# A macaron block in FP4 emulation: magnitudes in PSUM, quantisation in place, two-slot scores, and the low part of turned h by a subtracting matmul

### Which function is being tuned?

```python
def ffn(x):                      # weights 704x256, 704x256, 256x704
    gate = fp4_linear(x, w_gate)
    y = fp4_linear(x, w_up)
    return fp4_linear(silu(gate) * y, w_down)

def fp4_quant_dequant(x):        # blocks of 16 along the last dimension
    scale = max(max(abs(xb)) / 6, 1e-12)
    xn = xb / scale
    return GRID[searchsorted(MID, abs(xn))] * sign(xn) * scale   # GRID 0 .5 1 1.5 2 3 4 6

x = x + 0.5 * ffn(layernorm(x))
x = x + attention(layernorm(x))  # causal, 16 heads of 16, q = k = v
x = x + 0.5 * ffn(layernorm(x))
```

### What does the change do?

- Magnitudes are fp32 in a PSUM bank of their own (`mags`) instead of bf16 in SBUF; x is quantised two tiles at a time, h and the weights in halves, in place (`xb`, `hb` with three buffers, `w_src`).
- x_den moves to GpSimd; the separate scales of h and of the weights go, the sign now comes with the rounding, and `NUDGE` is taken out again in later factors.
- Turned h takes `turn_a` and `turn_b` together; its low part is made by a matmul with the negated identity into the same banks (`h_sub`) and a copy on ScalarE (`h_lo`). `down` uses 64 rows in its last piece and three matmuls in each.
- y is added to x by one VectorE instruction from PSUM (`add_y`).
- A group of four heads has one turned copy in two slots; the score is two matmuls of 32 and 16 rows for each head. The last two key tiles share one exponential.
- x turned, y and the attention output share the bank `near`. The four order tables are new: attention starts before the last h tiles of the first feed-forward are turned.

```diff
         duo = [ctx.enter_context(nc.psum_tensor(f"duo{i}", [P, 2, 512], F32)) for i in range(2)]
-        turn_a, turn_b, attn_o, attn_t = (
-            ctx.enter_context(nc.psum_tensor(n, [P, 512], F32))[:, :] for n in ("turn_a", "turn_b", "attn_o", "attn_t"))
-        h_bank = [turn_a, turn_b]
-        x_bank = turn_b[:, 0:D]
-        y_bank = turn_a[:, 0:D]
-        q_bank = [attn_t, turn_b]
+        turn = ctx.enter_context(nc.psum_tensor("turn", [P, 2, 512], F32))
+        turn_a, turn_b = turn[:, 0, :], turn[:, 1, :]
+        h_bank = turn[:, :, :].rearrange("p b n -> p (b n)")[:, 0:NI * P]
+        near = ctx.enter_context(nc.psum_tensor("near", [P, 512], F32))[:, :]
+        mags = ctx.enter_context(nc.psum_tensor("mags", [P, 512], F32))[:, :]
+        x_bank = near[:, 0:D]
+        y_bank = near[:, 0:D]
+        attn_o = near
+        q_bank = turn_b
+        o_bank = turn_a
 
...
+            mags_free = []
+
+            def take_mags(until, count):
+                if mags_free:
+                    act.wait_ge(*mags_free.pop())
+                mags_free.append((until, count))
+
...
+            def x_mags(j):
+                act.wait_ge(q["x_norm"], j + 1)
+                take_mags(q["x_code"], j + 1)
+                act.activation(mags[:, 0:2 * D], pair(xb, j), ACT.Abs, scale=MAGIC).then_inc(q["x_mag"], 1)
 
...
+            def h_mags(n):
+                act.wait_ge(q["h_norm"], n // 2 + 1)
+                take_mags(q["h_code"], n + 1)
+                act.activation(mags[:, 0:HALF], h_half(n), ACT.Abs, scale=MAGIC).then_inc(q["h_mag"], 1)
+
+            def h_hi(i):
+                act.wait_ge(q["h_turned"], i + 1)
                 at_least(act, q["y"], i - 1)
-                if r == 0:
-                    act.activation(hT_hi[:, i % 2, 0:HK, :], hk_pieces(h_bank[r]), ACT.Copy).then_inc(q["hT_hi"], 1)
-                else:
-                    act.activation(hT_hi[:, i % 2, 4, :], h_bank[r][:, 0:P], ACT.Copy)
-                    act.activation(hT_hi[0:IR, i % 2, 5, :], h_bank[r][0:IR, P:2 * P], ACT.Copy).then_inc(q["hT_hi"], 1)
-
-            def y_half(i):
-                act.wait_ge(q["y"], i + 1)
-                at_least(act, q["x_added"], i - 1)
-                act.activation(y_sb[:, i % 2, :], y_bank, ACT.Copy, scale=0.5).then_inc(q["y_read"], 1)
-
-            def q_hi(m):
-                act.wait_ge(at["q_turned"], m + 1)
-                at_least(act, at["q_parts"], m - 1)
-                act.activation(qT_hi[:, m % 2, :], q_bank[m % 2], ACT.Copy).then_inc(at["q_hi"], 1)
+                act.activation(hT_hi[:, i % 2, :, :], pieces(h_bank, NI), ACT.Copy).then_inc(q["hT_hi"], 1)
+
+            def h_lo(i):
+                act.wait_ge(q["h_sub"], i + 1)
+                act.activation(hT_lo[:, i % 2, :, :], pieces(h_bank, NI), ACT.Copy).then_inc(q["hT_lo"], 1)
+
...
+            def turn_h(i):
                 pe.wait_ge(q["h_quant"], i + 1)
-                wait_free(bank)
-                free_at[bank] = (q["hT_lo"], n + 1)
-                first, last = ((0, HK), (HK, NI))[r]
-                for k in range(first, last):
-                    rows = P if k < NI - 1 else IR
-                    mm = pe.transpose(h_bank[r][0:rows, (k - first) * P:(k - first + 1) * P],
-                                      h_q[:, i % 2, k * P:k * P + rows], ident[:, :])
+                for bank in ("turn_a", "turn_b"):
+                    wait_free(bank)
+                    free_at[bank] = (q["hT_lo"], i + 1)
+                h = hb[:, i % HBUF, :]
+                for k in range(NI):
+                    r = P if k < NI - 1 else IR
+                    mm = pe.matmul(h_bank[0:r, k * P:(k + 1) * P], h[:, k * P:k * P + r], ident[:, :],
+                                   start=(k % HK == 0), stop=False, is_transpose=True, skip_group_check=True)
                 mm.then_inc(q["h_turned"], 1)
+
+            def h_sub(i):
+
+                pe.wait_ge(q["hT_hi"], i + 1)
+                hi = hT_hi[:, i % 2]
+                pe.matmul(pieces(turn_a, HK), neg_ident[:, :], hi[:, 0:HK, :], start=False, stop=True,
+                          skip_group_check=True)
+                pe.matmul(turn_b[:, 0:P], neg_ident[:, :], hi[:, HK, :], start=False, stop=False, skip_group_check=True)
+                pe.matmul(turn_b[0:IR, P:2 * P], neg_ident[0:IR, 0:IR], hi[0:IR, HK + 1, :], start=False, stop=True,
+                          skip_group_check=True).then_inc(q["h_sub"], 1)
 
             def down(i):
                 if i == 0:
-                    pe.wait_ge(wsem["cleared"], 3)
                     pe.wait_ge(wsem["lo"], 2 * W)
-                pe.wait_ge(q["hT_lo"], 2 * i + 2)
-                wait_free("turn_a")
-                free_at["turn_a"] = (q["y_read"], i + 1)
+                pe.wait_ge(q["hT_lo"], i + 1)
+                wait_free("near")
+                free_at["near"] = (q["x_added"], i + 1)
                 hi, lo = hT_hi[:, i % 2], hT_lo[:, i % 2]
                 for k in range(NI):
-                    pe.matmul(y_bank, hi[:, k, :], dn_hi[:, k, :], start=(k == 0), stop=False)
-                    mm = pe.matmul(y_bank, hi[:, k, :], dn_lo[:, k, :], start=False, stop=(k == NI - 1))
-                    if k < NI - 1:
-                        pe.matmul(y_bank, lo[:, k, :], dn_hi[:, k, :], start=False, stop=False)
+                    r = P if k < NI - 1 else IR
+                    pe.matmul(y_bank, hi[0:r, k, :], dn_hi[0:r, k, :], start=(k == 0), stop=False)
+                    pe.matmul(y_bank, hi[0:r, k, :], dn_lo[0:r, k, :], start=False, stop=False)
+                    mm = pe.matmul(y_bank, lo[0:r, k, :], dn_hi[0:r, k, :], start=False, stop=(k == NI - 1))
                 mm.then_inc(q["y"], 1)
 
...
-                for hh in range(2):
-                    rows = slice(SLOTS * HD * hh, SLOTS * HD * hh + 3 * HD)
-                    mm = pe.matmul(duo[which][:, hh, 0:S - kt * P], keyT[rows, G % 2, hp, kt * P:(kt + 1) * P],
-                                   queryT[rows, G % 2, hp, kt * P:S], start=True, stop=True)
...
+                G, r = divmod(n, SC)
+                hp = r % 2
+                pe.wait_ge(at["q_parts"], G + 1)
+                for bank in range(2):
+                    wait_free(("duo", hp, bank))
+                    free_at["duo", hp, bank] = (at["probs"], n + 1)
+                for kt, to, width in score_parts(n):
+                    keys, queries = slice(kt * P, (kt + 1) * P), slice(kt * P, S)
+                    for hh in range(2):
+                        rows = slice(32 * (2 * hp + hh), 32 * (2 * hp + hh) + 32)
+                        pe.matmul(duo[hp][:, hh, to:to + width], qA[rows, G % 2, keys], qB[rows, G % 2, queries],
+                                  start=True, stop=False)
+                    for hh in range(2):
+                        rows = slice(32 * (2 * hp + hh), 32 * (2 * hp + hh) + HD)
+                        mm = pe.matmul(duo[hp][:, hh, to:to + width], qB[rows, G % 2, keys], qA[rows, G % 2, queries],
+                                       start=False, stop=True)
+                mm.then_inc(at["scores"], 1)
+
...
+            def x_grid_y(j):
+                dve.wait_ge(q["x_mag"], j + 1)
+                dve.scalar_tensor_tensor(out=pair(xb, j), in0=mags[:, 0:2 * D], scalar=1.5 * MAGIC, in1=pair(xb, j),
+                                         op0=ALU.max, op1=ALU.add).then_inc(q["x_y"], 1)
+
+            def x_grid_code(j):
+                dve.wait_ge(q["x_y"], j + 1)
+                dve.scalar_tensor_tensor(out=pair(xb, j), in0=mags[:, 0:2 * D], scalar=1.5 * MAGIC, in1=pair(xb, j),
+                                         op0=ALU.max, op1=ALU.subtract).then_inc(q["x_code"], 1)
 
...
-            def h_lo(n):
-                i, r = divmod(n, 2)
-                p = i % 2
-                dve.wait_ge(q["hT_hi"], n + 1)
-                if r == 0:
-                    dve.tensor_tensor(hT_lo[:, p, 0:HK, :], hk_pieces(h_bank[r]), hT_hi[:, p, 0:HK, :].bitcast(F32),
-                                      ALU.subtract).then_inc(q["hT_lo"], 1)
-                else:
-
-                    dve.tensor_tensor(hT_lo[:, p, 4, :], h_bank[r][:, 0:P], hT_hi[:, p, 4, :].bitcast(F32), ALU.subtract)
-                    dve.tensor_tensor(hT_hi[IR:P, p, 5, :], h_bank[r][0:IR, P:2 * P], hT_hi[0:IR, p, 5, :].bitcast(F32),
-                                      ALU.subtract).then_inc(q["hT_lo"], 1)
+            def h_grid_y(n):
+                dve.wait_ge(q["h_mag"], n + 1)
+                dve.scalar_tensor_tensor(out=h_half(n), in0=mags[:, 0:HALF], scalar=1.5 * MAGIC, in1=h_half(n),
+                                         op0=ALU.max, op1=ALU.subtract).then_inc(q["h_y"], 1)
+
+            def h_grid_code(n):
+                dve.wait_ge(q["h_y"], n + 1)
+                dve.scalar_tensor_tensor(out=h_half(n), in0=mags[:, 0:HALF], scalar=1.5 * MAGIC, in1=h_half(n),
```

(109 more changed lines are left out.)

480 lines of the change are left out of this document (218 added, 262 removed).

### Where does the old version spend its time?

One profiled execution on the slowest core, in us unless ns is written; L12 is line 12 of the kernel. 1 busy time (PEld: TensorE's weight loads), 2 busy tenths in 40 slices (PEclk: granted clock), 3 DMA queues, 4 the chain that ended last, 5 costly groups with the idle time before them and its releaser, 6 DMA issues. The chain is left out here.

```text
span 270.1 us, 4177 instructions; the slowest of 8 cores (267.3 to 270.1 us)
## 1 busy us (share of the span) xinstructions
PE 198.3 (73%) x1314; PEld 155.3 (57%) x1314; DVE 204.9 (76%) x411; ACT 133.6 (49%) x281; POOL 172.4 (64%) x227
## 2 busy tenths in 40 slices
PE   0004597765988986678898997979973988966765
PEld 0002367664987985565444443438972888965654
DVE  3669988899798999767767569883987799894410
ACT  2215375356345343239986888984443434341210
POOL 4499998989459567603644447793498686495411
PEclk9999999995999998879999999999996899997777
DMA  6910000000000000000000000000000000010010
GB/s 145 273 58 0 0 1 1 2 1 0 0 2 0 1 0 2 0 0 4 0 2 0 2 0 2 4 0 2 0 0 2 1 19 19 4 39 0 19 41 19
DMA packets 4021, 4.52 MB, mean 17 GB/s; under 512 B 288, under 2 KB 3744, under 8 KB 4000
## 3 DMA queue, kind: packets, MB, share of 16 engines
q1 hardware_dynamic: 4000, 4.26, 5.5%
HBM read 3.21 MB, written 1.05 MB: 16 GB/s over the span
## 5 line engine op out<-in xcount | busy, mean ns | idle before, releaser
L648 PE MATMUL duo<-gu_hi,xT_hi 128*128 128x352 f32 x128 | 44.3, 347 | 4.5 <-DVE h L816 4.5
L566 ACT ACTIVATE area<-duo 128x1024 f32<-128x1024 f32 (+3 forms) x64 | 42.6, 708 | 9.1 <-PE duo L708 9.0
L649 PE MATMUL duo<-gu_lo,xT_hi 128*128 128x352 f32 x128 | 41.9, 329 | 0.0
L677 PE MATMUL turn_a<-dn_hi,hT_hi 128*128 128x256 f32 x96 | 32.5, 338 | 10.2 <-DVE hT_lo L849 5.2
L461 POOL TENSOR_SCALAR_AFFINE_SELECT area<-area 128x512 f32<-128x512 f32 x32 | 21.1, 665 | 18.2 <-ACT area L566 18.2
L445 POOL TENSOR_TENSOR h_q<-h_code,h_ns 128x704 f32<-128x704 bf16 x16 | 24.1, 1506 | 13.4 <-DVE h_code L841 13.4
L651 PE MATMUL duo<-gu_hi,xT_lo 128*128 128x352 f32 x128 | 31.4, 327 | 0.0
L678 PE MATMUL turn_a<-dn_lo,hT_hi 128*128 128x256 f32 x96 | 31.0, 323 | 0.0
L677 PEld LDWEIGHTS turn_a<-dn_hi,hT_hi 128*128 128x128 f32 x96 | 22.3, 232 | 13.2 <-DVE hT_lo L849 6.4
L648 PEld LDWEIGHTS duo<-gu_hi,xT_hi 128*128 128x128 f32 x128 | 24.9, 195 | 5.9 <-issue 5.6
L450 POOL TENSOR_TENSOR x<-x,y_sb 128x256 f32<-128x256 f32 x16 | 14.3, 898 | 21.7 <-ACT y_sb L553 21.7
(11 more groups left out here) (131 smaller groups left out, 511.1 us busy)
## 6 DMA issues: line engine op xcount, KB each, us to landing
x<-in_L_attn_x SPq DMA_DIRECT2D x2, 512.0 KB, 8.3
out<-x SPq DMA_DIRECT2D x8, 128.0 KB, 1.7
area<-in_L_ffn_w_down SPq DMA_DIRECT2D x2, 352.0 KB, 7.8
area<-in_L_ffn_w_gate SPq DMA_DIRECT2D x1, 384.0 KB, 3.2
area<-in_L_ffn_w_up SPq DMA_DIRECT2D x1, 384.0 KB, 6.4
area<-in_L_ffn_w_gate SPq DMA_DIRECT2D x1, 256.0 KB, 7.3
area<-in_L_ffn_w_up SPq DMA_DIRECT2D x1, 256.0 KB, 7.9
area<-in_L_ffn_w_gate SPq DMA_DIRECT2D x1, 64.0 KB, 8.7
```

The costliest lines, as they stand in the source:

```text
L566: act.activation(prob[kt][:, 2 * hp:2 * hp + 2, :], duo[DUO_OF["score", n]][:, :, 0:S - kt * P], ACT.Exp, scale=float(HD) ** -0.5).then_in ...
L648: pe.matmul(o, hi[:, k, :], gu_hi[:, k, col:col + HALF], start=(k == 0), stop=False)
L649: pe.matmul(o, hi[:, k, :], gu_lo[:, k, col:col + HALF], start=False, stop=False)
L677: pe.matmul(y_bank, hi[:, k, :], dn_hi[:, k, :], start=(k == 0), stop=False)
```

### How fast was the old version?

| | |
|---|---|
| time, median of 3 runs | 273.83 us (272.06 to 274.17) |
| the profiled execution, slowest core: span | 270.1 us |
| TensorE (PE) busy | 198.3 us, 73% |
| VectorE (DVE) busy | 204.9 us, 76% |
| ScalarE (ACT) busy | 133.6 us, 49% |
| GpSimd (POOL) busy | 172.4 us, 64% |
| mean granted TensorE clock of the cores | 0.936 to 0.948 |
| TensorE waiting for the first weights | 20.6 us |

### Faster or slower?

Change in run time: -9.2%.

The kernel after took 249.12 us in the median of 4 runs (246.84 to 249.56), beside 273.08 us (272.06 to 274.17) for the kernel before: a ratio of 0.9077, 95% interval 0.9002 to 0.9153. It is 24 us faster by the medians and 25 us by the ratio. 260 us was forecast, with a range of 244 to 274.

What follows compares the result with a forecast made beforehand. VectorE was taken to bound the feed-forward stages and TensorE attention. 38 us less from TensorE's idle time and 24 us more work on it summed to -14 us, so 260 us, range 244 to 274.

Steps and rivals of the forecast that it cites:

- TensorE's added work: On TensorE, full in attention: score matmuls, subtracting matmuls and down's last low product, less half the query turns; about 24 us more.
- VectorE would fall from 205 to about 150 us: VectorE over the whole kernel: h subtraction gone, fewer key and query parts and x steps; about 150 us instead of 205.
- TensorE's idle time behind the start would fall from 50 to 10 to 15 us: TensorE after the first 25 us, nearly all in feed-forward: of about 50 us idle, all but 10 to 15 us goes.
- the sum of -14: Whole kernel: -38 us and +24 us on TensorE give -14 us, so 260 us.
- The scores were taken as at least 19 us: Attention, TensorE: four matmuls per score instead of two, 128 more at 0.15 to 0.25 us each, 19 us at least.
- The subtracting matmuls: TensorE: subtracting matmuls for h and the last low product of down together add about 10 us.
- half of the query turns: TensorE: half of the query turns goes, about 5 us less.
- ScalarE would stay level: ScalarE: stays about level, since h_lo takes the place of q_hi and y_half.
- The new order would let the last h tiles be filled with attention: End of first feed-forward: attention starts while the last h tiles are open, helping cut TensorE's idle time; no separate size.
- The strongest case against: Serial score matmuls, single magnitudes bank and shared bank hold up TensorE: 24 us added, only 18 saved, 280 us; slower 0.15.

### Why was the prediction right in direction and short in size?

The main cause of the 24 us is the one that was forecast: VectorE had held TensorE in the feed-forward stages, and it was relieved. With VectorE's instructions in the kernel before merely made narrower, its order and all else kept, the time fell by 20 us to 253.74; with 61 us of idle work put on VectorE in the kernel after, it rose by 46 us to 295.12. Both runs also moved GpSimd's busy time in the same sense, by 10 and by 14 us, and both changed the length of each tile's chain along with VectorE's load; which of these TensorE felt most is not separated. Around this cause stand three other amounts, each measured: work on TensorE that was added and costs about 21 us, an overlap of stages that gives 16 us, and a weight stage that is 7 us shorter.

The forecast was 260 us, from 38 us less idle time of TensorE and 24 us more work on it. On core 2 the span fell by 27.6 us: 34.4 us less idle time, 10.2 us more work, and 3.4 us less before the first matmul. So the direction and the relief were right, and the term that was mis-sized is TensorE's added work.

The table gives the stages, from the starts of the first gate-and-up matmul of each feed-forward in the timelines. The time at the lower clock is twice the span times what the mean clock of that core lacks to 1; idle is TensorE's, behind its first matmul.

| kernel (core) | first product | from there to the second feed-forward | second feed-forward to the end | span | idle | lower clock |
|---|---|---|---|---|---|---|
| before (2) | 39.5 | 143.8 | 86.8 | 270.1 | 51.2 | 35 |
| after (2) | 32.4 | 135.1 | 75.0 | 242.5 | 16.8 | 17 |
| before, VectorE narrower (2) | 40.0 | 136.3 | 74.1 | 250.4 | 40.3 | 14 |
| before, h's low part by matmul and copy (2) | 39.3 | 153.1 | 86.9 | 279.3 | 45.9 | 38 |
| after, 61 us more on VectorE (2) | 32.8 | 159.0 | 97.9 | 289.7 | 46.0 | 54 |
| after, attention apart (2) | 32.2 | 147.4 | 75.2 | 254.8 | 27.2 | 28 |
| after, h's low part on VectorE (7) | 32.6 | 131.7 | 70.5 | 234.8 | 19.6 | 14 |
| after, one score pass (0) | 31.9 | 123.6 | 75.0 | 230.5 | 19.4 | 3 |

Two of these starts in the timelines, of before and of after:

```profile
183.31 0.43 PE L648 MATMUL duo<-gu_hi,xT_hi 128*128 128x352 f32 x1
```
```profile
167.54 0.43 PE L644 MATMUL duo<-gu_hi,xT_hi 128*128 128x352 f32 x1
```

Point by point:

- VectorE would fall from 205 to about 150 us. It fell to 153. Right.
- TensorE's idle time behind the start would fall from 50 to 10 to 15 us. It fell from 51.2 to 16.8, 2 us outside the figure. The reasons given, VectorE's relief and attention started early, hold but are not all of it. The narrower VectorE in the kernel before takes 11 of the 34 us (to 40.3), the early start of attention takes 10 (27.2 without it, 16.8 with it), and the weight stage 3; the other 10 us are not separated. In time, the narrower VectorE alone gives the whole gain of the second feed-forward (86.8 to 74.1 us, against 75.0 in the kernel after, which has the subtracting matmuls as well).
- TensorE would get 24 us more work. This is the step that was mis-sized, and with it the sum of -14. TensorE's busy time on core 2 rose by 10.2 us, from 198.3 to 208.5. The scores were taken as at least 19 us, 128 more matmuls at 0.15 us or more each. Summed from start to start, waits left out, they rose only from 20.4 to 28.0 us (core 2, as all sums here): a second pair of 512 columns adds 0.25 us for both, 0.12 us each. The sizing took durations from the timeline of before, 0.51 us for two and 0.61 us for four; a pair's duration of 0.51 us stands against 0.44 us to the start of the next matmul, and against 0.25 us for a pair right behind another. The subtracting matmuls took 11.3 us, where about 10 were said for them and the added products of `down`; half of the query turns gave back 4.4 us, where 5 were said. The rest of the difference lies in work that was there before: `down` went from 43.0 to 42.2 us although it has 16 matmuls more, and the turns of h from 13.5 to 11.1 us. With VectorE merely narrower in the kernel before, the same matmuls were busy for 9.4 us less, at a higher mean clock. The forecast had nothing for this.
- The weight stage was not in the sum at all. The first product starts 7.1 us earlier, 32.4 instead of 39.5 us; the narrower VectorE in the kernel before did not move it (40.0), and every kernel with the new weight stage starts it at 32 to 33 us. Half of it is there when the first weights reach TensorE. GpSimd starts the multiplication that it waits for at 19.00 us before and at 15.53 us after; before, the scale and the normalisation of the next weights stand ahead of it (0.39 and 1.49 us), and two steps of the layernorm on four columns take 0.91 and 1.08 us instead of 0.20 and 0.28. Where the other half went wasn't tried. GpSimd's timeline, before (core 2), then after:

```profile
14.78 1.08 POOL L328 TENSOR_TENSOR ffn_norm_newton<-ffn_norm_newton,ffn_norm_var 128x4 f32<-128x4 f32 x1
...
17.55 1.49 POOL L384 TENSOR_TENSOR area<-area,w_rs 128x768 f32<-128x768 f32 x1
19.00 1.49 POOL L395 TENSOR_TENSOR area<-area,w_ns 128x768 f32<-128x768 bf16 x1
```
```profile
14.17 0.28 POOL L325 TENSOR_TENSOR ffn_norm_newton<-ffn_norm_newton,ffn_norm_var 128x4 f32<-128x4 f32 x1
...
15.53 1.50 POOL L386 TENSOR_TENSOR w_src<-w_src,w_den 128x768 f32<-128x768 f32 x1
```

- ScalarE would stay level: 133.6 to 131.8 us. Right.
- The new order would let the last h tiles be filled with attention. It does, and is worth 16 us; with attention put behind the first feed-forward in all four orders the ratio to before is 0.966 instead of 0.908. The forecast had no number of its own for it; it lay inside the idle time.
- The strongest case against, that the one bank of magnitudes and the shared bank hold up TensorE, did not come. In front of its writes to the shared bank `near` TensorE waits 1.2 us in all for x and 0.9 us for the attention output to be read, and 2.1 us for the low part of h that it multiplies (core 2). For h, ScalarE waits 6.3 us in all until VectorE has read the bank of magnitudes, and VectorE 7.6 us until ScalarE has filled it; both engines have room for that.

The amounts close roughly: -20 (VectorE), -7 (weights), -16 (overlap), +11.4 (second score pass) and +10 (low part of h by matmul and copy instead of on VectorE) give -22 us, beside -24 to -25 measured. They were not measured in the same surroundings, so the sum is a check and no proof. The +10 is the surprise in the change itself: the subtracting matmul for the low part of h, with its copy on ScalarE, makes the kernel slower. With h's low part made by one VectorE subtraction instead, the kernel's ratio to before was 0.871 instead of 0.908. The matmuls and the copy kept 13.5 us off VectorE, which by then was no longer the fullest engine, and put 11 us on TensorE, which was. Put alone into the kernel before, where VectorE was the fullest, they cost 9 to 10 us as well: VectorE had 18 us less, TensorE was busy for 15 us more, and its idle time fell by 5 us only. So 18 us less on VectorE brought no gain here: what the step puts on TensorE and on the chain of a tile counted for more, and these two are not separated.

### What carries over to other kernels?

Before moving work between engines, read from the stage which engine will be the fullest after the move, and what the move adds to it and to the handovers of a tile. Less work on VectorE paid 20 us; the same engine relieved by a matmul and a copy elsewhere cost 9 to 10 us, in the kernel where VectorE was the fullest and in the one where TensorE was. To size added matmuls, take start to start inside a run of the same kind, not durations. And try the relief alone: making one engine's instructions narrower, with all else kept, told in one run what that engine's steps were worth (20 us), and putting idle work on it told the same from the other side. Look at the other engines in both runs, as here GpSimd's time moved along.

### What did the runs show of the hardware?

Up to nearly half of VectorE's relief was no work at all, but time that instructions took beyond the least that the same step took elsewhere in the run. Least, median and longest durations (ns) of the same steps, before (core 2), then after:

```profile
L798 DVE SCALAR_TENSOR_TENSOR x_y<-x_mag,x_n x16: 361/758/1622, 30.6 to 216.1; 128x256 f32<-128x256 bf16 x16
...
L789 DVE TENSOR_SCALAR x_den<-x_max,floor_std x16: 191/246/1465, 21.2 to 210.1; 128x16 f32<-128x16 f32 x16
...
L419 POOL TENSOR_SCALAR x_ns<-x_max,scale_rstd x16: 345/374/1826, 25.0 to 211.5; 128x16 f32<-128x16 f32 x16
```
```profile
L798 DVE SCALAR_TENSOR_TENSOR xb<-mags,xb x8: 677/691/692, 22.9 to 187.5; 128x512 f32<-128x512 f32 x8
...
L420 POOL TENSOR_SCALAR x_ns<-x_max,scale_rstd x16: 340/341/348, 21.8 to 190.5; 128x16 f32<-128x16 f32 x16
```

Before, a step of 16 columns on VectorE took up to 1465 ns and one on GpSimd up to 1826 ns; after, where the magnitudes come from PSUM, the spread of the two steps shown is 2%; y and code of h go from 460 to 527 ns. Mean less least, times 16, over y and code of x and of h and x_den of the kernel before gives (818 - 361) + (650 - 355) + (1008 - 828) + (1058 - 823) + (553 - 191) = 1529 ns a tile, an estimate of 24 us, beside the 52 that VectorE lost; by the same count some 3 us stay in the h steps of the kernel after, and 6 of the 24 are those of x_den, which left VectorE altogether. In the kernel with idle work put on VectorE, the added instructions, with both inputs in SBUF, have such a spread too: 1610 ns at the least and 2653 at the most (core 3), and the longest of GpSimd's multiplications of h was 2777 ns, at a median of 1392. The Trainium skill, SBUF — State Buffer, section Who interferes with whom, states that a DVE instruction with two SBUF inputs contends with a GpSimd instruction that reads SBUF, and one with at most one SBUF input outside the 2-port modes does not. The traces agree with that rule: the steps whose first input moved to PSUM lost their spread. For x_den, which moved to GpSimd, no run here separates the cause.

Two score matmuls of a pair, on different rows of the array, cost 0.25 us together for 512 columns when they follow another pair, while one of 352 columns on all rows goes by in 0.16 us, at which rate one of 512 would take 0.23 us (an estimate). The Trainium skill, TensorEngine Tiling (Array Packing), section Key Properties, says that different tiles can execute in parallel; the 0.25 us for two agrees with that.

The clock. Cores of one execution of the kernel after, and their mean granted clock:

```profile
core 1: 239.1 us, clock 0.986
...
core 5: 247.2 us, clock 0.945
```

The same work, with 7 us at the lower level on one core and 27 us on the other, differs by 8.1 us: 0.4 us for each of these microseconds, from two cores. In the kernel before the low stretches follow gaps of TensorE in the feed-forward stages (clock 0.89 from 55 to 85 us, with TensorE busy for 24.1 of 30 us); in the kernel after there is one, in attention from 97 us on, behind 60 us in which TensorE was idle for 3.5 us. The table above has the two kinds together: before, all 35 us are of the first kind; with VectorE merely narrower 14 us of it are left, and by the slope the 21 us less are worth some 8 of the 20 us (an estimate); in the kernel after all 17 us are of the second kind. What starts the second kind no run here was made to show; with one of the two score passes left out 3 us of it stayed on core 0.
